# Order of TensorE's work in the token step of an AdaLN and mixture-of-experts kernel

## The diff under test

In TensorE's step, `flip_y` moves from ahead of the first part of `integrate` to behind it, ahead of `project`; and `logits` moves from between the second and the third part of `integrate` to behind the third. No instruction is added or taken away, and no other engine's list changes.

```diff
                 def alive(*works):
                     for lag, work in works:
                         if n.plus(lag).inside(NTOK):
                             work(n.plus(lag))
-                alive((0, flip), (-4, rank), (-2, flip_s), (-3, flip_y))
+                alive((0, flip), (-4, rank), (-2, flip_s))
                 inner = integrate(n.plus(-1)) if n.plus(-1).inside(NTOK) else iter(())
                 next(inner, done_)
-                alive((-2, project))
+                alive((-3, flip_y), (-2, project))
+                next(inner, done_)
                 next(inner, done_)
                 alive((-3, logits))
-                next(inner, done_)
                 if n.is_first():
                     shift_rest()
```

## The program it belongs to

```python
def _L0_cond_ref(x, ...):                      # x: 2 x 1024 tokens of 256, 6 parts of 256 side by side
    h = _ln(x, pw_g[pathway_ids], pw_b[pathway_ids])
    h = _ln(h, cp_g[compartment_ids], cp_b[compartment_ids])
    t = _ln(x, tm_g[time_steps], tm_b[time_steps])
    m, n, r = x + ..., x + ..., x + ...        # one vector of each batch added
    s = _ln(x, ms_g[scale_type], ms_b[scale_type])
    w = jax.nn.softmax(aw)
    cat = jnp.concatenate([w[0] * h, w[1] * t, w[2] * m, w[3] * n, w[4] * r, w[5] * s], axis=-1)
    return _ln(jax.nn.silu(cat @ int_W1 + int_b1) @ int_W2 + int_b2, int_g, int_be)

def _L0_ffn_ref(y, w_gate, w1, w3, w2):        # 8 experts, hidden width 896, the best 2 of each token
    probs = jax.nn.softmax(jnp.einsum('th,eh->te', y, w_gate), axis=-1)
    topw, topi = jax.lax.top_k(probs, 2)
    ...                                        # weighted sum of w2(silu(w1 y) * (w3 y)) over the two
x = x + _L0_ffn_ref(_L0_cond_ref(x, ...), ...)
```

## Baseline

| what | value |
|---|---|
| median of 3 runs | 460.72 us (460.51 to 461.07) |
| the profiled execution: time, span of the core | 458.31 us, 456.5 us |
| busy over the span: PE, DVE, ACT, POOL | 85%, 60%, 53%, 38% |
| 80 to 95 us (token steps): PE, DVE, ACT, POOL busy | 14.08, 12.25, 10.52, 10.88 of 15 us |
| 80 to 95 us: granted TensorE clock | 1.00 |
| PE's waits from 30 to 160 us, before L1342 for L705 (`flip_y` for `norm_y`) | 6.4 us in 10 waits |
| PE's waits from 30 to 160 us, before L1370 for L1048 (`rank` for `seen`) | 3.2 us in 2 waits |

### Profiler output for the unedited kernel

One profiled execution on the slowest core, in us unless ns is written; L12 is line 12 of the kernel. 1 busy time (PEld: TensorE's weight loads), 2 busy tenths in 40 slices (PEclk: granted clock), 3 DMA queues, 4 the chain that ended last, 5 costly groups with the idle time before them and its releaser, 6 DMA issues.

```text
span 456.5 us, 10711 instructions
## 1 busy us (share of the span) xinstructions
PE 389.5 (85%) x2496; PEld 270.6 (59%) x2532; DVE 275.8 (60%) x898; ACT 240.3 (53%) x494; POOL 173.7 (38%) x176
## 2 busy tenths in 40 slices
PE   5789989999995157879779999999999999999962
PEld 3367768778874024546446666666666666666541
DVE  2888888778865788878764454544545445443420
ACT  3737666776666087777744453453544535444420
POOL 3535678777555402545532212122121221212121
PEclk9679999999999568999999999999999999999986
DMA  7976677888879642345446656465565655657581
GB/s 256 340 261 185 240 231 262 269 243 274 254 228 332 219 163 54 64 83 96 75 75 115 101 90 117 89 111 105 85 119 93 103 113 84 118 96 96 89 104 14
DMA packets 93971, 69.03 MB, mean 151 GB/s; under 512 B 71032, under 2 KB 88457, under 8 KB 93563
## 3 DMA queue, kind: packets, MB, share of 16 engines
q1 hardware_dynamic: 85338, 55.07, 47.3%
q0 software_dynamic: 8032, 13.15, 15.0%
q10 hardware_dynamic: 576, 0.53, 0.4%
HBM read 39.86 MB, written 12.36 MB: 114 GB/s over the span
## 4 chain that ended last, share of the span: by engine, by line
PE 49%; issue 14%; POOL 11%; DVE 9%; DMA 8%; ACT 5%; SPq 1%; POOLq 1%; DVEq 0%; ACTq 0%
PE bank L1404 15%; PE bank L1402 15%; PE bank L1403 13%; DMA both<-both 5%; POOL routed_rows L585 4%; POOL both L554 2%; POOL q_ L559 2%; PE bank L1411 2%; DVE both L1167 2%; DMA both<-routed_rows 1%; POOL r_y L559 1%; DVE both L1180 1%; POOL pw_idx L551 1%; ACT both L794 1%; PE bank L1282 1%
## 5 line engine op out<-in xcount | busy, mean ns | idle before, releaser
L1402 PE MATMUL bank<-w_all,both 128*128 x576 | 175.1, 310 | 17.4 <-DVE both L1167 7.6
L1404 PE MATMUL bank<-w_all,both 128*128 x576 | 174.7, 310 | 2.0 <-issue 0.2
L1403 PE MATMUL bank<-w_all,both 128*128 x541 | 163.2, 305 | 0.0
L627 POOL DMA_INDIRECT out_rows<-both,tok x36 | 57.7, 1603 | 186.6 <-DVE both L1196 174.3
L1402 PEld LDWEIGHTS bank<-w_all,both 128*128 128x128 f16 x576 | 56.8, 99 | 50.2 <-issue 25.6
L785 ACT CAST both<-both 128x512 f16<-128x512 f32 x72 | 40.7, 565 | 81.0 <-DVE both L1175 64.7
L1180 DVE TENSOR_TENSOR both<-both 128x512 bf16<-128x512 f32 x72 | 50.6, 703 | 48.9 <-ACT both L785 48.9
L1175 DVE TENSOR_TENSOR both<-both,bank 128x512 f32<-128x512 f32 x72 | 44.2, 614 | 56.0 <-PE bank L1404 55.0
L1404 PEld LDWEIGHTS bank<-w_all,both 128*128 128x128 bf16 x576 | 57.0, 99 | 26.9 <-issue 1.3
L1403 PEld LDWEIGHTS bank<-w_all,both 128*128 128x128 f16 x576 | 56.8, 99 | 26.5 <-issue 1.1
L778 ACT ACTIVATE both<-bank 128x512 f32<-128x512 f32 x72 | 38.9, 540 | 45.7 <-PE bank L1404 45.5
(11 more groups left out here) (152 smaller groups left out, 495.3 us busy)
## 6 DMA issues: line engine op xcount, KB each, us to landing
w_all<-in_w_exp SPq DMA_DIRECT2D x16, 1008.0 KB
both<-routed_rows SPq DMA_DIRECT2D x38, 129.0 KB, 2.1
w_all<-in_w_exp SPq DMA_DIRECT2D x2, 2048.0 KB, 9.2
both<-in_x_t SPq DMA_DIRECT2D x16, 128.0 KB
out_rows<-w_all SPq DMA_DIRECT2D x16, 128.0 KB
w_all<-in_x SPq DMA_DIRECT2D x2, 768.0 KB, 11.5
w_all<-in_w_exp SPq DMA_DIRECT2D x1, 1280.0 KB, 7.2
both<-both SPq DMA_TRANSPOSE x72, 3.2
```

The lines of the kernel that those rows point to most:

```text
L627: nc.gpsimd.indirect_dma_start(out, bass.IndirectOffsetOnAxis(ap=tok[t.parity][:, 0:1], axis=0), yo[:, t.parity, :], None, compute_op=ALU. ...
L1402: mm(o, x_hi, w(w_hi, 0), start=first, stop=False)
L1403: mm(o, x_hi, w(w_lo, 1), start=False, stop=False)
L1404: return mm(o, x_lo, w(w_hi, 0), start=False, stop=last)
```

## Expected

The prediction took a new logits-to-logits loop through VectorE's blocked list, norm_y, copy_s1 and project to set the token step, 7.7 us against 7.10; 460.7 + 9 gave about 470 us, range 464.5 to 477.

## On the chip

The kernel now needs 2.8% more time.

The kernel with the change took 472.54 us (median of four runs, 470.70 to 475.95), the kernel before 460.62 us beside it (458.73 to 461.07): ratio 1.0275, 95% interval 1.0208 to 1.0343, so about 12 us slower. The profiled execution took 471.64 us with a span of 469.8 us, against 458.31 and 456.5.

What follows compares the result with a forecast made beforehand.

Steps and rivals of the forecast that it cites:

- The loop's length: Token steps: logits' end through variance, r_y, norm_y, copy_s1 and project to the next logits: 7.7 us with handoffs, against 7.10.
- The slack it read behind the logits: Token steps before the change: variance ready at 126.12 us, r_y starting only at 127.21, about a microsecond of slack.
- Thirteen steps at 0.6 us, about 8 us: Thirteen token steps have both the logits before and the full products behind; each loses 0.6 us, about 8 us in all.
- The added microsecond for the first steps: First token steps, where VectorE is fuller, may lose somewhat more; the sum adds 9 us where thirteen steps gave about 8.
- The other side, 455 us: Token steps: later logits fit, loop under 7.1 us, flip_y's waits go: 6 us less; faster by over 0.2% had chance 0.07.
- The delay passes to the end whole: End of the token stage: the experts start from the plan there and take the stage's delay over whole.

## Looking back

### Why the prediction was right, and which terms were off

The prediction was 470 us, 464.5 to 477, slower; measured were 472.54 us, ratio 1.0275 (1.0208 to 1.0343).

**The main cause.** The logits, moved behind the last eight matmuls of the step, end about 1.7 us later (4.08 us behind the start of `project` in place of 2.35). VectorE's list is in order, with `max` on the logits ahead of the rest of the output statistics, so it stands still (22.4 us of waits for the logits, against 4.3 before), and two things come late by nearly the same amount: behind the statistics the root on GpSimd, `norm_y` on ScalarE, the copy of s1 behind it, and `project` on TensorE; and the end of the routing, for which `rank` on TensorE waits. The period over twelve steps rose from 7.08 to 7.75 us. With the logits alone moved the kernel took 476.6 us, 4.1% more, with `flip_y` alone moved 458.2 us, 0.4% less. "PSUM — Partial Sum Buffer" in the Trainium skill, section "Engine vs sequencer instructions", says that VectorE's, ScalarE's and GpSimd's queues are strictly first in, first out; this case's traces agree: the statistics' first instruction was done by 124.28 us and the second stood until 126.49, behind `max`.

**The loop's length: right.** The prediction joined pieces of the old trace into a loop of 7.7 us from logits to logits. The new trace closes it in 7.65: 0.97 us from the logits' end to the variance, 0.08 to the root, 0.87 to `norm_y`, 1.59 to the end of the copy of s1, 0.06 to `project`, 4.08 to the next logits' end. The slack it read behind the logits, about a microsecond, was there and was used up. What had set the old period of 7.08 us is, by the chain of waits from 59 to 121 us of the old trace, GpSimd's own list of gathers, scatters and roots; so of the 1.7 us by which the logits moved only 0.67 a step became time.

**Thirteen steps at 0.6 us, about 8 us: right.** The fourteenth `norm_y`, thirteen steps behind the first, is 8.7 us late.

**The added microsecond for the first steps: the wrong term.** The prediction set it aside for early steps with a fuller VectorE. They lost less than the others: the fourth `norm_y` was 1.1 us late, 0.3 to 0.4 a step. What came instead was at the end of the stage: one step took 8.86 us in place of 6.36, 2.5 us more, as TensorE waited 1.57 us at `rank` and then had half its clock for some 3.5 us; the next lost 0.5 us. With `rank` moved behind the shift and x products the wait and the half clock were gone, and this step took 6.80 us. So some 2 us of the profiled kernel's loss are this one step's, and the clock was not in the prediction.

**What the prediction did not see: a second loop.** The routing now ends late too, and `rank` stands in front of TensorE's step. After the change this wait is the largest of TensorE, 16.0 us in 16 waits, and the profile puts the loss there. It is of nearly the same length: the logits end at 118.42 us, `seen`, the routing's last result, lets `rank` go at 120.12, the next logits end at 126.11, 7.69 us. In that same turn the copy of s1 was done at 121.97 us and the matmuls ahead of `project` at 122.01, so the two ways ended 0.04 us apart. The chain of waits goes through `rank` in eight steps in a row, from 66.08 to 120.12 us, and through `norm_y` in the next two (start and duration in us, then engine, tile and line):

```profile
119.90 0.17 DVE seen L1048
120.12 0.18 PE bank L1370
...
127.49 0.18 DVE oh_sum L1043
127.78 0.23 DVE nm_y L1012
...
128.50 0.58 ACT w_all L683
129.07 0.27 ACT w_all L684
129.34 0.28 ACT w_all L677
129.68 0.28 PE bank L1353
```

The prediction had `norm_y` wait for the statistics and the root alone. In VectorE's list `nm_y` also stands behind the whole routing, and there the two tie as well: the root was done at 127.72 us, the routing's last instruction started at 127.69, and `nm_y` at 127.78.

Opened alone, by putting `rank` behind the shift and x products, the second loop gave no gain in the period (7.76 us); the waits at `rank` fell to 4.2 us and those at `flip_y` and `project` rose to 7.7 and 7.1. With ScalarE's copies also ahead of `norm_y` and `project` ahead of `flip_y`, the period fell to 7.41 us. So the loop through `norm_y` is enough to hold the steps at 7.75 us, shown by the traces' periods and not by the times, 468.7 and 468.4 us. That `rank`'s loop alone would have held them too is read from the trace and was not shown by a run, since the edit meant for it (the statistics ahead of `max`) held the routing for GpSimd's root and took 475.0 us. Whether late logits also cost through the slots and scatters stays open: in the kernel with the period of 7.41 us VectorE waited 11.2 us for the scatters.

**The other side, 455 us: its waits were real, its gain was not.** It had the later logits fit and 6 us of waits go. Hiding `flip_y`'s wait of 6.4 us for `norm_y` won 2 us when done alone, as 4.1 us of waits appeared before `project`. Beside late logits the same move is worth more: 476.6 us without it, 472.5 with it. Part of that is the clock, as without it three steps took 9.6 to 9.9 us, some 3.5 of them at half the clock.

**The delay passes to the end whole: right, within some 2 us.** The experts start from the plan. Its end came 11.6 us later, and the rest of the profiled kernel took 299.5 us in place of 297.8; the timed difference is 11.9 us. Over the eight traces this rest is 296.4 to 299.7 us.

### What to carry to other kernels

When an instruction moves later on one engine, look up who waits for it and what stands behind that wait in the other engine's list, then close the loop with durations from the old trace and compare it with the old period. After the change, the largest wait is not yet the cause: where two ways round are nearly equal, the records name the one that comes first in the engine's list, and taking it away only moves the wait. And a repair that joins two independent chains in one in-order list can close a loop of its own.

### What the runs showed of the hardware

Waits of 0.7 to 1.0 us a step left the granted clock at 1.00 in most steps, but behind a wait of 1.57 us it read 0.50 to 0.67 (0.50 is 1.2 GHz) for some 3.5 us, in which the four x products took 1.91 us in place of 1.03. Such a step was about 2 us longer. The length of the wait did not decide it. With the logits alone moved, the clock fell in this way behind three pairs of waits (0.88 and 0.28 us, 0.97 and 0.21, 0.97 and 0.16) and not behind equal pairs in the steps beside them, and after a wait of 1.58 us that ended at 151.08 us it stayed at 1.00 until 160. An order that changes no instruction can so cost clock as well as time.
